# Expert tiles of 256 rows instead of 128 in a graph layer with a mixture of experts

**Profile.** The page is one execution under the profiler, slowest core; times in us unless marked ns, Lnnn a source line. Parts: engine busy times, 40 slices in busy tenths (PEclk is TensorE's granted clock), DMA queues, the critical chain, the costliest instruction groups (busy, mean ns, idle before and its releaser), DMA issues.

```text
span 591.8 us, 12693 instructions
## 1 busy us (share of the span) xinstructions
PE 393.6 (67%) x3866; PEld 334.9 (57%) x3866; DVE 421.4 (71%) x1029; ACT 246.7 (42%) x626; POOL 171.3 (29%) x213
## 2 busy tenths in 40 slices
PE   3100199893569999999999965544008899999300
PEld 1000099672458999999998854543007667777200
DVE  4999840566997988999965788877993555555276
ACT  0790000693674455555540022236106667677200
POOL 4210130356200000000000010676752788655400
PEclk9999965797758999999999965555556999999855
DMA  7200000000585595674559120232335677766296
GB/s 217 76 14 0 4 26 1 2 0 14 126 183 97 114 132 101 138 134 112 114 116 297 40 92 0 73 109 91 124 119 89 132 136 145 145 133 129 81 393 225
DMA packets 141510, 63.26 MB, mean 107 GB/s; under 512 B 122426, under 2 KB 134400, under 8 KB 141324
## 3 DMA queue, kind: packets, MB, share of 16 engines
q1 hardware_dynamic: 131660, 48.33, 35.9%
q0 software_dynamic: 5760, 14.14, 7.6%
q10 hardware_dynamic: 4032, 0.03, 0.6%
HBM read 16.99 MB, written 18.76 MB: 60 GB/s over the span
## 4 chain that ended last, share of the span: by engine, by line
PE 53%; DVE 25%; issue 6%; DMA 5%; SPq 4%; ACT 3%; POOL 2%; DVEq 1%; POOLq 0%; ACTq 0%
PE bank L1358 23%; PE bank L1471 6%; PE bank L1483 6%; PE bank L1376 5%; PE bank L1328 5%; DVE arena L898 4%; PE bank L1344 4%; DMA arena<-arena 3%; SPq L529 3%; DVE X L1275 2%; DVE X L1277 2%; DVE emax L1143 1%; PE bank L1334 1%; POOL dispatched_rows L670 1%; PE bank L1416 1%
## 5 line engine op out<-in xcount | busy, mean ns | idle before, releaser
L1358 PE MATMUL bank<-arena 128*128 128x256 f16 x1250 | 150.6, 274 | 1.6 <-DMA arena<-arena 1.6
L1358 PEld LDWEIGHTS bank<-arena 128*128 128x128 f16 x1250 | 119.0, 98 | 15.3 <-issue 1.9
L743 ACT ACTIVATE arena<-bank 128x400 f16<-128x400 f32 x200 | 88.1, 508 | 82.8 <-PE bank L1376 77.4
L1030 DVE SCALAR_TENSOR_TENSOR X<-bank,rsdown,X 128x256 f32<-128x256 f32 x125 | 58.1, 480 | 31.7 <-PE bank L1358 31.7
L1471 PE MATMUL bank<-arena 128*128 128x128 f16 x672 | 61.6, 230 | 27.8 <-DMA arena<-dispatched_rows 24.6
L1471 PEld LDWEIGHTS bank<-arena 128*128 x672 | 49.4, 100 | 40.0 <-issue 30.1
L679 POOL DMA_INDIRECT expert_rows<-arena x56 | 57.2, 1022 | 44.1 <-DVE arena L1256 32.8
L1376 PE MATMUL bank<-second,arena 128*128 128x100 f16 x800 | 57.8, 223 | 16.7 <-DVE second L1021 12.1
L670 POOL DMA_INDIRECT dispatched_rows<-arena x50 | 49.8, 995 | 43.9 <-DVE arena L1130 27.4
L1376 PEld LDWEIGHTS bank<-second,arena 128*128 128x128 f16 x800 | 49.9, 106 | 21.9 <-ACT arena L743 11.1
L1021 DVE TENSOR_TENSOR arena<-iotah,second 128x2048 f16<-128x2048 f16 x50 | 60.8, 1217 | 1.5 <-PE bank L1376 1.4
(11 more groups left out here) (276 smaller groups left out, 541.2 us busy)
## 6 DMA issues: line engine op xcount, KB each, us to landing
arena<-expert_rows SPq DMA_DIRECT2D x5, 1280.0 KB, 12.2
second<-in_L_ffn_w SPq DMA_DIRECT2D x16, 256.0 KB, 3.9
X<-in_x SPq DMA_DIRECT2D x4, 768.0 KB
out<-X SPq DMA_DIRECT2D x4, 640.0 KB
dispatched_rows<-arena SPq DMA_DIRECT2D x9, 130.0 KB
arena<-in_L_ffn_b SPq DMA_DIRECT2D x1, 1024.0 KB, 5.6
arena<-dispatched_rows SPq DMA_TRANSPOSE x56
expert_rows<-arena POOLq DMA_INDIRECT x56
```

The source lines that it names most:

```text
L743: act.activation(CNT[:, t % 2, :].rearrange("p (a d) -> p a d", a=NT)[:, :, g * SD:(g + 1) * SD], bank[g % CB][:, 0:NT * SD].rearrange("p ...
L1030: dve.scalar_tensor_tensor(X[:, a, :], half_slot(n), rsdown[:, a:a + 1], X[:, a, :], ALU.mult, ALU.add).then_inc(s_aa, 1)
L1358: last = mm(half_slot(n), AT[:, d % (2 * BT), c * BT + q, :], H[:, s, d, :], start=(j == 0 and s == 0), stop=(j == BT - 1 and s == 1))
```

**Starting point.**

| | before |
|---|---|
| median of three runs | 593.33 us (593.31 to 593.67) |
| profiled execution, its own time | 593.71 us |
| its span, first to last instruction | 591.8 us |
| busy over the span: TensorE, VectorE, ScalarE, GpSimd | 67%, 71%, 42%, 29% |
| mean granted TensorE clock | 0.824 of full speed |
| first transposed load of the expert stage | 442.5 us after the span's start |
| first read-back of scattered rows | 558.7 us |

**Task.**

```python
x = x + gnn(layernorm(x), W, edge_index)
t = layernorm(x)                                  # 3125 x 256
probs = softmax(t @ router_w.T)                   # 8 experts
rw, re = top_k(probs, 2); rw = rw / rw.sum(-1)
out = t
for e in range(8):
    h = gelu(t @ w1[e] + b1[e])                   # 256 -> 256
    out = out + combine[:, e:e+1] * (h @ w2[e] + b2[e])
x = x + out
```

**Change tried.** A tile has 256 rows (TR), so there are 32. The hidden layer's matmuls stream 256 columns; the output is made in two halves of 128 rows, each with its own bank, scaling and scatter. Gelu, the split into parts and the load of notes run once per 256 rows. The transposed load stays at 128 rows, two for each tile. The ring of transposed tiles has 4 places of 256 rows instead of 8 of 128. Groups keep 8 tiles, so there are 4 instead of 7. The zeroed rows behind each expert's last row are 256.

```diff
-        XR = 8
+        XR = 4
+        TR = 2 * P
-        REG = NP + P
+        REG = NP + TR
-        MT = (2 * N - NE) // P + NE
+        MT = (2 * N - NE) // TR + NE
...
         def load_notes(eng, j, row):
-            eng.dma_start(infos[:, j, :], xs[bass.ds(row, P), D:D + 2].bitcast(F32)).then_inc(s_inf[j // GT], 16)
+            eng.dma_start(infos[:, 2 * j:2 * j + 2, :],
+                          xs[bass.ds(row, TR), D:D + 2].bitcast(F32).rearrange("(h p) c -> p h c", p=P)).then_inc(s_inf[j // GT], 16)
...
             for end in ends:
-                sp.dma_start(xs[bass.ds(end, P), :], zrow[:]).then_inc(s_zero, 16)
+                for h in range(2):
+                    sp.dma_start(xs[bass.ds(end + h * P, P), :], zrow[:]).then_inc(s_zero, 16)
...
                 if j >= XR:
                     sp.wait_ge(s_hid, j - XR + 1)
-                sp.dma_start_transpose(xts[:, u, :, :], xs[bass.ds(row, P), 0:D].bitcast(F16)).then_inc(s_xt[u], 16)
+                for h in range(2):
+                    sp.dma_start_transpose(xts[:, u, :, h * P:(h + 1) * P],
+                                           xs[bass.ds(row + h * P, P), 0:D].bitcast(F16)).then_inc(s_xt[u], 16)
...
-            for j in range(MT):
+            for i in range(2 * MT):
+                j = i // 2
...
-                pool.wait_ge(s_yd, j + 1)
-                pool.indirect_dma_start(ybuf, bass.IndirectOffsetOnAxis(idxI[:, j:j + 1], 0),
-                                        ysb[:, j % YR, :], None, bounds_check=2 * NP - 1,
+                pool.wait_ge(s_yd, i + 1)
+                pool.indirect_dma_start(ybuf, bass.IndirectOffsetOnAxis(idxI[:, j, i % 2:i % 2 + 1], 0),
+                                        ysb[:, i % YR, :], None, bounds_check=2 * NP - 1,
...
-                    act.activation(hidf[:, j % 2, f * P:(f + 1) * P], bank[j % HB][:, f * P:(f + 1) * P], ACT.Gelu,
+                    act.activation(hidf[:, j % 2, f * TR:(f + 1) * TR], bank[j % HB][:, f * TR:(f + 1) * TR], ACT.Gelu,
...
-                            last = mm(bank[j % HB][:, f * P:(f + 1) * P],
+                            last = mm(bank[j % HB][:, f * TR:(f + 1) * TR],
...
-                for k in range(KD):
-                    for a, (sh, sw) in enumerate(PARTS):
-                        last = mm(bank[3 + j % 4][:, 0:D], hid[:, j % HB, sh, k * P:(k + 1) * P],
-                                  wparts[:, bass.ds(expert[j], 1), 1, sw, k * D:(k + 1) * D].rearrange("p e w -> p (e w)"),
-                                  start=(k == 0 and a == 0), stop=(k == KD - 1 and a == 2))
-                last.then_inc(s_y, 1)
+                for h in range(2):
+                    i = 2 * j + h
+                    if i >= 4:
+                        pe.wait_ge(s_yd, i - 3)
+                    for k in range(KD):
+                        for a, (sh, sw) in enumerate(PARTS):
+                            last = mm(bank[3 + i % 4][:, 0:D], hid[:, j % HB, sh, k * TR + h * P:k * TR + (h + 1) * P],
+                                      wparts[:, bass.ds(expert[j], 1), 1, sw, k * D:(k + 1) * D].rearrange("p e w -> p (e w)"),
+                                      start=(k == 0 and a == 0), stop=(k == KD - 1 and a == 2))
+                    last.then_inc(s_y, 1)
```

More of the change, by code:

```diff
@@ L138, in gnn_moe @@
         yplanes = arena[:, 0:2 * NT * 2 * D].bitcast(F32).rearrange("p (t k d) -> p t k d", k=2, d=D)
-        xts = half(XR * 2 * D).rearrange("p (u c n) -> p u c n", u=XR, n=P)
-        hid = half(HB * 2 * 2 * P).rearrange("p (m s n) -> p m s n", m=HB, s=2)
-        hidf = half(2 * 2 * 2 * P).bitcast(F32).rearrange("p (m n) -> p m n", m=2)
+        xts = half(XR * 4 * D).rearrange("p (u c n) -> p u c n", u=XR, n=TR)
+        hid = half(HB * 2 * 2 * TR).rearrange("p (m s n) -> p m s n", m=HB, s=2)
+        hidf = half(2 * 2 * 2 * TR).bitcast(F32).rearrange("p (m n) -> p m n", m=2)
         rows16 = half(RB * BT * ROW).rearrange("p (c q w) -> p c q w", c=RB, q=BT)
@@ L243, in gnn_moe @@
         zrow = moe(P, [ROW // 2], I32)
[L244 to L248, removed]
+        badI = moe(P, [MT, 2], I32)
+        infos = moe(P, [MT * 2, 2], F32)
+        otherI = moe(P, [MT, 2], I32)
+        samef = moe(P, [MT, 2], F32)
+        lane2 = moe(P, [2], F32)
+        idxI = moe(P, [MT, 2], I32)
         b1t = moe(P, [KD, MT], F32)
@@ L282, in gnn_moe @@
         bank = [ctx.enter_context(nc.psum_tensor(f"bank{i}", [P, 512], F32)) for i in range(8)]
-        xs = nc.dram_tensor("dispatched_rows", [NE * REG + P, ROW // 2], I32, kind="Internal").ap()
+        xs = nc.dram_tensor("dispatched_rows", [NE * REG + TR, ROW // 2], I32, kind="Internal").ap()
         ybuf = nc.dram_tensor("expert_rows", [2 * NP, D], F32, kind="Internal").ap()
@@ L407, in gnn_moe @@
         LO = (range(0), range(0), range(0, 3), range(3, 6), range(6, 10))
-        ZEROS = NE + 1 + -(-2 * (NP - N) // P)
+        ZEROS = 2 * (NE + 1) + -(-2 * (NP - N) // P)
         EXPO = float(127 + 15 + 126 - (D.bit_length() - 1))
@@ L507, in _ @@
                          b2.rearrange("e d -> (e d)").unsqueeze(0).to_broadcast([P, NE * D])).then_inc(s_b2, 16)
-            sp.dma_start(xs[NE * REG:NE * REG + P, :], zrow[:]).then_inc(s_zero, 16)
+            for h in range(2):
+                sp.dma_start(xs[NE * REG + h * P:NE * REG + (h + 1) * P, :], zrow[:]).then_inc(s_zero, 16)
             for a in range(2 * N, 2 * NP, P):
@@ L540, in _ @@
             for u in range(YR):
-                sp.wait_ge(s_ret[u], 16 * len(range(u, MT, YR)))
-            sp.wait_ge(s_y, MT)
+                sp.wait_ge(s_ret[u], 16 * len(range(u, 2 * MT, YR)))
+            sp.wait_ge(s_y, 2 * MT)
             planes = ybuf.rearrange("(t p k) d -> p t k d", p=P, k=2)
@@ L672, in _ @@
                                                 oob_is_err=False).then_inc(s_disp[c % RB], 16)
-            for j in range(MT):
-                if j % GT == 0:
+            for i in range(2 * MT):
+                j = i // 2
+                if i % (2 * GT) == 0:
                     pool.wait_ge(s_idx2, j // GT + 1)
-                pool.wait_ge(s_yd, j + 1)
-                pool.indirect_dma_start(ybuf, bass.IndirectOffsetOnAxis(idxI[:, j:j + 1], 0),
-                                        ysb[:, j % YR, :], None, bounds_check=2 * NP - 1,
-                                        oob_is_err=False).then_inc(s_ret[j % YR], 16)
-                if j == 0:
+                pool.wait_ge(s_yd, i + 1)
+                pool.indirect_dma_start(ybuf, bass.IndirectOffsetOnAxis(idxI[:, j, i % 2:i % 2 + 1], 0),
+                                        ysb[:, i % YR, :], None, bounds_check=2 * NP - 1,
+                                        oob_is_err=False).then_inc(s_ret[i % YR], 16)
+                if i == 0:
                     pool.wait_ge(s_xlo, NT)
-                if j < NT:
-                    pool.tensor_scalar(X[:, j, :], X[:, j, :], xgain[:, j:j + 1], xshift[:, j:j + 1],
+                if i < NT:
+                    pool.tensor_scalar(X[:, i, :], X[:, i, :], xgain[:, i:i + 1], xshift[:, i:i + 1],
                                        ALU.mult, ALU.add).then_inc(s_xup, 1)
@@ L812, in _ @@
                 if j >= HB:
-                    act.wait_ge(s_y, j - HB + 1)
+                    act.wait_ge(s_y, 2 * (j - HB + 1))
                 act.activation(hid[:, j % HB, 0, :], hidf[:, j % 2, :], ACT.Copy,
@@ L1193, in _ @@
             dve.wait_ge(s_tail, 1)
-            link(dve.tensor_scalar(tiles, n, float(P - 1), None, ALU.add))
+            link(dve.tensor_scalar(tiles, n, float(TR - 1), None, ALU.add))
             link(dve.tensor_copy(countsI[:], tiles))
-            link(dve.tensor_scalar(countsI[:], countsI[:], 7, None, ALU.arith_shift_right))
+            link(dve.tensor_scalar(countsI[:], countsI[:], 8, None, ALU.arith_shift_right))
             link(dve.tensor_copy(tiles, countsI[:]))
@@ L1207, in _ @@
             link(dve.tensor_tensor(first, jtab[:], first, ALU.subtract))
-            link(dve.tensor_scalar(cnt, first, float(P), None, ALU.mult))
+            link(dve.tensor_scalar(cnt, first, float(TR), None, ALU.mult))
             link(dve.tensor_scalar(first, ej, float(NE - 1), None, ALU.min))
@@ L1223, in _ @@
             link(dve.tensor_tensor(cnt, first, cnt, ALU.subtract))
-            link(dve.tensor_scalar(cnt, cnt, lane[:], None, ALU.is_le))
-            dve.tensor_scalar(badI[:], cnt, -1.0, None, ALU.mult)
+            dve.tensor_copy(lane2[:, 0:1], lane[:])
+            link(dve.tensor_scalar(lane2[:, 1:2], lane[:], float(P), None, ALU.add))
+            for h in range(2):
+                link(dve.tensor_scalar(samef[:, :, h], cnt, lane2[:, h:h + 1], None, ALU.is_le))
+            dve.tensor_scalar(badI[:], samef[:], -1.0, None, ALU.mult)
             dve.wait_ge(s_es, 1)
@@ L1239, in read_notes @@
                 dve.wait_ge(s_inf[g], 16 * GT)
-                link(dve.tensor_tensor(samef[:, at], infos[:, at, 1], ej[:, at], ALU.is_equal))
```

(33 more changed lines are left out.)

**Forecast.** SyncE's queue was to bound the expert stage: four groups, 99 us, last transpose at about 542 us, plus about 8.5 us, so TensorE ends near 550.5 instead of 553.8; about 3.5 us less, 590 us, range 582 to 598.

**Outcome.** Slower: a run takes 1.1% more time than it did.

The changed kernel takes 599.43 us (median of 6 runs, 598.27 to 601.28), the kernel before 593.32 us in the same rounds. The ratio is 1.0108, with a 95% interval of 1.009 to 1.0126: slower. The profiled execution has a span of 599.0 us, against 591.8 us; it was 1.4 us slower than the median of its kernel, so the spans differ by 7.2 us and the medians by 6.1.

What follows compares the result with a forecast made beforehand.

Steps and rivals of the forecast that it cites:

- the strongest way to the other side: Expert stage: transposes crowded by scatters follow at 1.5 us, four groups make 109 us, kernel about 599 us; slower had 0.22.
- TensorE's gain: Expert stage matmuls: 104.5 us before, 80 us after; alone about 24 us back, not expected to show.
- the tail: After the last transpose: about 8.5 us to TensorE's end; then last scatter, reload of rows and final sum stay unchanged.
- the pace of the queue: SyncE's queue, expert stage: 1.34 us a transpose, 24.8 us a group, four groups 99 us, last issued at about 542 us.
- GpSimd's work in the stage: Expert stage scatters at 1.02 us, with 0.59 us of scaling beside each of the first 25: 80 us, following.
- TensorE's work: Expert stage: 24 matmuls of 256 columns a tile, 2.5 us; 32 tiles make 80 us.
- The part behind the last scatter: End of the kernel: reload of the rows and final sum stay as they were.

**Why the prediction was wrong.**

The prediction was 590 us, 3.5 us faster; measured were 599.43 us, 6.1 us slower. The prediction named a time of about 599 us as the strongest way to the other side, with a chance of 0.22 for slower. The time came so by luck: that way wanted the transposed loads to follow each other at 1.5 us and to fill 109 us, with the rest unchanged. Measured were 103.2 us of loads, most of them 1.34 us apart, and a longer way behind them.

**The main cause: SyncE's queue kept the pace, and the tail behind it grew.** The prediction said that TensorE's gain would not show, because SyncE's queue, which still loads 128 rows at a time, becomes the limit with 64 loads instead of 56. That held. With GpSimd's scalings and the notes (the small loads that tell where each row goes) both moved early, putting the 16 note loads of SyncE's queue on ScalarE's took the kernel from 597.16 to 587.47 us, and the end of the last load moved by about as much as the end of the last scatter (10.6 and 9.9 us). So there was no gain; the 7.2 us of loss between the two profiled spans are 1.3 us of a later start, 1.2 us more of loads and 4.7 us more from the last load to the last scatter. The loads grew so little because eight more of them, 10.7 us at 1.34 us each, were nearly paid for by the note loads, which fell from 28 to 16 on this queue and gave back 8.5 us, and by three fewer reads of row numbers.

**The padding is as large as the loss.** 8192 rows are walked instead of 7168, for 6250 that exist. Without the three empty tiles, six loads and six scatters, the kernel took 592.27 us, as good as level with the kernel before (ratio 0.9978, 0.9962 to 0.9994). Its loads ran from 443.53 to 537.56 us, 7.9 us less than before the change, and its last scatter came 19.2 us behind them, 6.1 us more than before. So the larger tile saves time on the queue and loses nearly all of it behind the last load; the empty tiles then make it slower.

**The step that failed: the pace of the queue.** The prediction took 1.34 us a transpose from the first four, which ran unhindered, and made 99 us of 64 transposes, four sets of notes and the reads of row numbers. Measured were 103.2 us. The loads do follow each other at about 1.34 us, but seven times, 7 to 11 loads apart, one held the queue for 1.56 to 2.25 us instead of 1.19, together 5.5 us more. The kernel before has them too, seven among its 56, up to 2.38 us. In the row of eight loads in 12.07 us that the prediction read, one load held the queue for 1.69 us; the prediction put the extra 0.5 us down to the read of the row numbers. The 1.5 us of the other side was read from eight loads that hold a longer one (2.06 us) and a read as well. The stage also began 1.3 us later, with the end of the dispatch ahead of it; in the other runs with tiles of 256 rows it began at 442.7 to 443.5 us, so a part of that belongs to this one execution. So the last load ended at 546.98 us; the forecast had it issued at 542.

**The step that failed: the tail.** The prediction let TensorE end 8.5 us behind the last load and the tail behind TensorE stay as it was. TensorE ended at 556.74 us, 9.8 us behind the end of the last load (before the change it was 9.4). But the last scatter ended 8.1 us behind TensorE, and before it was 3.7 us: this is the largest term that the prediction had at nothing. Before, GpSimd had waited between many of the later blocks, and three scatters were left when TensorE ended. Now the last 20 scatters, from 539.52 us on, run back to back, 1.28 us apart, and TensorE is done when six are still to come. It was a misreading of a row as well: the prediction priced a scatter at its mean busy time, 1.02 us, where starts are 1.28 us apart, so GpSimd's work in the stage is not 80 but 95 us (39 x 1.28 + 25 x 1.79 with a scaling between). The Trainium skill, "Perfetto Trace Analysis", section "GPSIMD Engine Instruction", advises to time such instructions by the spacing of their starts; this trace agrees, with 1015 ns of mean span against that spacing.

**Yet GpSimd's scalings were not what cost the time.** With the 25 scalings moved ahead of the scatters, the kernel took 599.51 us: no change, as the scatters of the last 20 blocks still could not begin before the last group's notes had come. With the notes of each group loaded ahead of its transposes it took 598.33 us; VectorE's 13.2 us of waiting for notes went, and TensorE waited 12.8 us longer for rows. With both it took 597.16 us. So scalings and order together were worth about 2 us of the loss.

**What held.** TensorE's work shrank about as foretold: its 24 matmuls of a tile took 2.62 us at full pace (12 every 1.31 us), against 2.5 in the forecast. The part behind the last scatter stayed, 34.2 us against 34.3.

**What stays open.** Why some transposes hold the queue longer was not tried. Nor how the longer way from the last load to the last scatter divides: after the last hidden layer the outputs of three tiles of 256 rows are still to be made, against three of 128 before, and in every run with all 32 tiles the last 20 scatters follow each other at 1.28 to 1.33 us on the mean. Both would lengthen it; no run made the scatters fewer or faster by themselves.

**What to carry to other kernels.**

When a change makes one engine's instructions larger and fewer, list which instructions stay at the old size, and multiply those by the new count, padding included: here the transposed loads stayed at 128 rows and grew from 56 to 64 on a queue that was already close to TensorE's pace. Price a queue by the spacing of starts over a long stretch, not by its best four instructions or by a mean span. If an edit only moves a wait from one engine to another and the time stays, look for what both waits hang on; here it was the issuing queue, and moving small loads to another engine's queue was worth 9.7 us. And work out the part behind the limit again, even where the change seems not to touch it: here the part from TensorE's end to the last scatter was left as it stood, and it grew by 4.4 us.

**What the runs showed of the hardware.**

One VectorE instruction was held for nearly as long as GpSimd worked without a pause beside it. In the kernel before, with its 25 scalings moved early, GpSimd began them at 440.79 us, 0.07 us after VectorE had begun a split of the expert weights. That one split took 13.57 us instead of 0.75 and ended at 454.29 us, when GpSimd was at its last scaling; TensorE began 12.8 us later for it, and the kernel took 603.94 us instead of about 593.8. The Trainium skill, "SBUF — State Buffer", section "Who interferes with whom", says that a VectorE instruction with two inputs in SBUF contends with a GpSimd instruction that reads SBUF; the trace agrees, and the loss was almost all VectorE's: GpSimd's scalings took 0.54 to 0.57 us each, but for the last with 1.57. A mean over the six splits, 2.9 us, hides that five of them took 0.74 to 0.88 us.

A transposed load of 128 rows holds SyncE's queue for 1.19 us at the least. The median was 1.19 us with the DMA engines 0.33 busy (440 to 450 us) and with them 0.90 busy (500 to 520 us), and in each kernel with 64 loads about one in ten held it 0.2 to 1.6 us longer.
